# Transposing z by DMA instead of on the matrix engine, in a fused gated-scan and ternary block

## The chip, the cores and the metric

The kernel runs on one core of one Trainium2 chip. The metric is the device time of the whole program in microseconds. Three runs of the kernel before took 1382.36, 1384.09 and 1386.29 us; the median is 1384.09.

A core has five engines that run their own instruction streams in order and meet only at semaphores: PE (matrix multiply; its output lies in eight PSUM banks), VectorE (DVE), ScalarE (ACT), GpSimd (POOL) and SyncE (SP), which here only issues DMA transfers.

## What is computed

x has shape 2 x 8192 x 512, float32. All of it passes through two blocks with a residual each:

```python
x = x + layernorm(attn(layernorm(x)))
x = x + layernorm(ffn(layernorm(x)))

# attn(r): xn = layernorm(r, ln_w, ln_b)
#   alpha = sigmoid(xn @ W_alpha.T + b_alpha);  u = xn @ W_B.T + b_B
#   h[t] = alpha[t] * h[t-1] + u[t]              (scan along the 8192 rows)
#   y = h @ W_C.T + b_C + D * r
# ffn(z):  xh = z @ Hadamard(512)
#   scale = max(|xh|) / 7 by row;  xq = round(xh / scale) * scale
#   wq = ternary(weight) with one scale by row;  out = xq @ wq.T
```

## The kernel before

The rows are cut into 128 tiles of 128 rows (T = 128 partitions x 512 columns). A pipeline written out by hand works on many tiles at once: in beat s each engine does its part of tile s, of tile s-1 (t1), s-5 (t5), s-6 (t6), s-9 (t9), s-10 and so on up to s-16. The sequence inside a beat is the order of the lines in each engine's function `beat(k0, s)`, and every operation waits on a counting semaphore for its inputs and for its buffer to be free. `beats` writes beats 0 to 15 out, then runs a hardware loop (`Fori`) over 16 beats at a time for beats 16 to 127, and writes out the last 16 beats (17 on SP) for the drain. In the first ten beats `prepare(s)` adds the preparation of the weights.

What happens to a tile, with the engines and lines of the file before:

- Beat s: SP loads x into one of 16 slots of `xt` (L931); VectorE takes its mean and variance (bn_stats `st_x` L438, bn_aggr L448) and forms two variances plus epsilon, `ve_x` (L457, L459). GpSimd raises both to the power -0.5, `rs_x` (L871).
- t1: VectorE forms the bias `nb_x` (L382), the product `r1` of both roots (L403) and `er` (L421); ScalarE normalizes to `n1` (L737) and writes its fp16 high part (L756), GpSimd its low part (L859), and SP has the DMA engines transpose both, `nT` (L947). GpSimd forms `dx` = n1 * D for t2 (L851).
- t5: PE computes UU and AL (12 matmuls each, L561, three passes of high and low parts). ScalarE takes AL through the sigmoid into `al` (L771) and then scales UU in its bank (L777).
- t6: VectorE scans `hf` from al and UU (L378). ScalarE writes the fp16 high part of hf (L731), GpSimd the low part (L854). UU has one bank, so the next UU on PE waits for this scan.
- t9: PE computes YY from the parts and W_C (bias matmul L574 and 12 matmuls L579), in two banks in turn.
- t10: VectorE forms YY * gr + dx (L396), its statistics (L411, L426) and `ve_y` (L434); GpSimd the root `rs_y` (L862); VectorE `cy` (L468), `mu` (L476) and the residual sum x1 in place in xt (L480). ScalarE squares x1 + mu and sums by row, `ssz` (L782); this overwrites the YY bank.
- t11: VectorE `ve_z` (L390), GpSimd `rs_z` (L847), VectorE `nb_z` (L415), ScalarE the normalized z in `zb` (L760), GpSimd two butterfly stages of the Hadamard transform over the columns (L867, L868 into w1; L876, L877 into `w2`).
- t12: PE transposes w2 (float32, four 128x128 blocks) into the bank TB (L598). ScalarE writes TB's fp16 high part (L746), VectorE the low part (L443), both in `zT`. PE multiplies these by a 128x128 sign matrix: the rest of the transform, XH (L621, eight matmuls). VectorE takes the largest magnitude by row, `amx` (L488).
- t13: VectorE the step `qs` (L386) and its reciprocal `qi` (L400); ScalarE rounds (L742) and writes `q16` (L750); SP transposes it by DMA, `qT` (L943).
- t14: PE computes FF (four matmuls, L591). VectorE scales it (L429), takes statistics (L451, L473) and `ve_f` (L492); GpSimd the root `rs_f` (L880).
- t15: VectorE `mr_f` (L407) and `nb_f` (L462), ScalarE the shifted row in `ob` (L765), VectorE the final sum (L484). Beat s-16: SP stores it (L941).

PE's order in a beat is FF(t14), TB(t12), UU(t5), AL(t5), XH(t12), YY(t9). VectorE's begins with the scan and ends with x1, the final sum, amx and ve_f. SP's order is load, a wait for the low part of n1, store, qT, nT.

Of the kernel before, what the change touches and what calls it, by code (L numbers as in the profile page):

```python
# [21 lines left out]
ALU = mybir.AluOpType  # L22
# [11 lines left out]
TINY = 1e-30  # L34
W_TOP = 2.0 ** 14
# [9 lines left out]
def gated_scan_ternary_block(nc, x, Wa, ba, WB, bB, WC, bC, D, lw, lb, FW, ident, signs, out):  # L45
# [11 lines left out]
    with ExitStack() as ctx:  # L57
# [83 lines left out]
        top, gtop, ginv, Gp, btop = [one[:, n:n + 1] for n in range(5)]  # L141
# [7 lines left out]
        def turned(n):  # L149
# [10 lines left out]
        q_turned = [sem(f"q_turned{n}") for n in range(2)]  # L160
        (lw_loaded, ident_loaded, row_loaded, d_loaded, wc_loaded, fw_loaded, memset_done, prep_v, wl_done, w_scaled,
         w_turned, w_hi, w_lo, wlb_done, sums_done, norms_done, top_done, wc_hi, bnx_done, aggx_done, tx_done,
         powx_done, nbx_done, r1_done, er_done, gr_done, n1_done, hi1_done, lo1_done, AL_done, U_done,
         sig_done, uev_done, scan_done, hhi_done, hlo_done, dx_done, Y_done, yev_done, bny_done, aggy_done,
         ty_done, powy_done, x1_done, cy_done, mu_done, sqz_done, tz_done, powz_done, powf_done, nbz_done, z_done, bf1_done,
         bf2_done, T2_done, hi2_done, lo2_done, XH_done, amax_done, step_done, recip_done, q_done, q16_done, F_done,
         fev_done, bnf_done, aggf_done, tf_done, mrf_done, nbf_done, shift_done, final_done) = [sem(n) for n in (
            "lw_loaded", "ident_loaded", "row_loaded", "d_loaded", "wc_loaded", "fw_loaded", "memset_done", "prep_v",
            "wl_done", "w_scaled", "w_turned", "w_hi", "w_lo", "wlb_done", "sums_done", "norms_done", "top_done",
            "wc_hi", "bnx_done", "aggx_done", "tx_done", "powx_done", "nbx_done", "r1_done", "er_done", "gr_done",  # L170
            "n1_done", "hi1_done", "lo1_done", "AL_done", "U_done", "sig_done", "uev_done", "scan_done",
            "hhi_done", "hlo_done", "dx_done", "Y_done", "yev_done", "bny_done", "aggy_done", "ty_done",
            "powy_done", "x1_done", "cy_done", "mu_done", "sqz_done", "tz_done", "powz_done", "powf_done", "nbz_done",
            "z_done", "bf1_done", "bf2_done", "T2_done", "hi2_done", "lo2_done", "XH_done", "amax_done", "step_done",
            "recip_done", "q_done", "q16_done", "F_done", "fev_done", "bnf_done", "aggf_done", "tf_done", "mrf_done",
            "nbf_done", "shift_done", "final_done")]
# [37 lines left out]
        def _(dve):  # L214
            count = [0]
# [59 lines left out]
            def wc_scale():  # L275
# [704 lines left out]
```

## Time and profile before

| | |
|---|---|
| median of three runs | 1384.09 us |
| the profiled execution, its own time | 1386.26 us |
| its span (first to last instruction) | 1384.5 us |
| PE busy | 1273.3 us (92%) |
| VectorE busy | 1208.5 us (87%) |
| GpSimd busy | 1113.6 us (80%) |
| ScalarE busy | 936.9 us (68%) |
| mean granted clock of PE | 0.969 |
| DMA, share of 16 engines | 38.0% |

How to read it: a busy share is the time in which the engine has an instruction under way, over the span. The start-to-start distance of two neighbouring instructions is what an instruction costs its engine when nothing waits; its duration is longer, because the end of one overlaps the start of the next. The granted clock is PE's clock as a share of 2.4 GHz. A timeline row gives the start, the duration, the engine, the line and, in brackets, how long the engine had been idle before it and who released it.

### The profile page before, as it was taken

The page shows a single profiled execution, that of the slowest core. Times are in us where ns is not written, and L with a number is a line of the kernel's source. Part 1 is how long each engine was busy: PE and PEld are TensorE (multiplying, and loading weights), DVE is VectorE, ACT ScalarE, POOL GpSimd, SP SyncE. Part 2 cuts the span into 40 slices and gives each one's busy share as a digit, 9 for nine tenths or more (in the row PEclk, how much of TensorE's full clock was granted, in tenths as well). Part 3 has the DMA queues.
Part 4 walks back from the last instruction along what each step waited for, and adds up shares of the span by engine and source line. Part 5 has one row for each costly group of instructions (what it writes and reads, how often), then busy time and mean ns, then how long its engine had stood idle before and what let it go on. Part 6 is the DMA issues. An engine that isn't in the chain of part 4 may idle for free.

```text
span 1384.5 us, 25624 instructions
## 1 busy us (share of the span) xinstructions
PE 1273.3 (92%) x6732; PEld 644.9 (47%) x6856; DVE 1208.5 (87%) x3783; ACT 936.9 (68%) x1587; POOL 1113.6 (80%) x1438
## 2 busy tenths in 40 slices
PE   3269999999999999999999999999999999999973
PEld 2024545554555545554455545554455545555541
DVE  5485899998999989998999989998999989999896
ACT  4435677776777767776777767776777777777663
POOL 5455888888888888888888888888888888888662
PEclk8679999999999999999999999999999999999995
DMA  7021344343434443344344343434443444343122
GB/s 230 16 46 46 73 89 99 92 96 90 99 92 95 95 94 95 93 100 89 93 95 99 88 98 91 100 87 93 96 100 87 107 82 101 87 107 80 47 58 68
DMA packets 245918, 124.43 MB, mean 90 GB/s; under 512 B 210336, under 2 KB 210464, under 8 KB 245792
## 3 DMA queue, kind: packets, MB, share of 16 engines
q1 hardware_dynamic: 245792, 122.84, 38.0%
q8 instruction: 68, 1.11, 0.4%
q14 instruction: 58, 0.48, 0.1%
HBM read 38.90 MB, written 33.55 MB: 52 GB/s over the span
## 4 chain that ended last, share of the span: by engine, by line
PE 77%; DVE 6%; POOL 6%; issue 5%; DMA 3%; ACT 2%; SPq 0%; POOLq 0%; DVEq 0%; ACTq 0%
PE YY L579 21%; PE UU L561 21%; PE AL L561 20%; PE FF L591 7%; PE XH L621 3%; PE TB L598 3%; DMA qT<-q 3%; POOL n L859 1%; DVE hf L378 1%; POOL xt L805 1%; POOL hf L811 1%; POOL hT L854 1%; ACT n L737 1%; DVE FF L429 1%; DVE YY L396 0%
## 5 line engine op out<-in xcount | busy, mean ns | idle before, releaser
L561 PE MATMUL UU<-nT,WBT 128*128 128x512 f16 x1536 | 361.7, 386 | 41.7 <-issue 22.0
L579 PE MATMUL YY<-WCT,hT 128*128 128x512 f16 x1536 | 352.4, 379 | 6.5
L561 PE MATMUL AL<-nT,WaT 128*128 128x512 f16 x1536 | 352.8, 379 | 0.0
L561 PEld LDWEIGHTS UU<-nT,WBT 128*128 128x128 f16 x1536 | 150.9, 99 | 204.5 <-issue 34.5
L561 PEld LDWEIGHTS AL<-nT,WaT 128*128 128x128 f16 x1536 | 150.5, 98 | 182.3 <-issue 1.9
L579 PEld LDWEIGHTS YY<-WCT,hT 128*128 128x128 f16 x1536 | 150.3, 98 | 166.5
L851 POOL TENSOR_TENSOR dx<-n,Dbc 128x512 f32<-128x512 f32 x128 | 162.3, 1268 | 75.5 <-ACT n L737 50.3
L765 ACT ACTIVATE ob<-xt,nb_f 128x512 f32<-128x512 f32 x128 | 92.4, 722 | 177.7 <-DVE nb_f L462 177.7
L378 DVE TENSOR_TENSOR_SCAN hf<-al,hf,UU 128x512 f32<-128x512 f32 x120 | 153.5, 1279 | 47.7 <-ACT UU L777 27.0
L771 ACT ACTIVATE al<-AL,cols 128x512 f32<-128x512 f32 x128 | 99.4, 777 | 100.0 <-PE AL L561 100.0
L859 POOL TENSOR_TENSOR n<-n 128x512 f16<-128x512 f32 x128 | 150.4, 1175 | 20.0 <-ACT n L756 19.7
L854 POOL TENSOR_TENSOR hT<-hf,hT 128x512 f16<-128x512 f32 x128 | 148.3, 1158 | 18.9 <-ACT hT L731 18.8
L847 POOL TENSOR_TENSOR rs_z<-ve_z,pw 128x1 f32<-128x1 f32 x128 | 70.1, 548 | 101.6 <-DVE ve_z L390 101.4
L591 PE MATMUL FF<-ternT,qT 128*128 128x512 f16 x512 | 134.7, 386 | 18.1 <-DMA qT<-q 13.0
L731 ACT ACTIVATE hT<-hf 128x512 f16<-128x512 f32 x128 | 80.6, 629 | 104.4 <-DVE hf L378 104.4
L396 DVE SCALAR_TENSOR_TENSOR YY<-YY,gr,dx 128x512 f32<-128x512 f32 x128 | 97.0, 758 | 33.1 <-PE YY L579 32.6
L737 ACT ACTIVATE n<-xt,nb_x,rs_x 128x512 f32<-128x512 f32 x128 | 102.4, 800 | 12.0 <-DVE nb_x L382 11.9
L760 ACT ACTIVATE WC_raw<-xt,nb_z,rs_z 128x512 f32<-128x512 f32 x128 | 103.3, 807 | 0.0
L488 DVE TENSOR_REDUCE amx<-XH 128x1 f32<-128x512 f32 x128 | 88.2, 689 | 14.0 <-PE XH L621 8.6
L484 DVE SCALAR_TENSOR_TENSOR ob<-FF,rs_f,ob 128x512 f32<-128x512 f32 x128 | 95.0, 743 | 3.5 <-ACT ob L765 3.5
L742 ACT ACTIVATE qm<-XH,qi 128x512 f32<-128x512 f32 x128 | 87.7, 685 | 15.4 <-DVE qi L400 14.6
L867 POOL TENSOR_TENSOR w<-WC_raw 128x256 f32<-128x256 f32 x128 | 92.9, 726 | 4.2 <-ACT WC_raw L760 4.2
(140 smaller groups left out, 2414.3 us busy)
## 6 DMA issues: line engine op xcount, KB each, us to landing
xt<-in_L_attn_x_dram SPq DMA_DIRECT2D x128, 256.0 KB, 2.7
out_dram<-ob SPq DMA_DIRECT2D x128, 256.0 KB, 2.2
nT<-n SPq DMA_TRANSPOSE x128, 3.2
qT<-q SPq DMA_TRANSPOSE x128, 2.5
hf<-in_L_attn_W_alpha_w_dram SPq DMA_DIRECT2D x4, 256.0 KB, 5.0
hf<-in_L_attn_W_B_w_dram SPq DMA_DIRECT2D x4, 256.0 KB, 7.0
WC_raw<-in_L_attn_W_C_w_dram SPq DMA_DIRECT2D x1, 1024.0 KB, 8.1
FW_raw<-in_L_ffn_weight_dram SPq DMA_DIRECT2D x1, 1024.0 KB, 11.2
```

Source lines behind the costliest of these rows:

```text
L378: nc.vector.tensor_tensor_scan(hf[:, (t6 // G) % 2, t6 % G, :], al[:, t6 % 2, :], UU[:, :], start, ALU.mult, ALU.add).then_inc(scan_done, 1)
L396: nc.vector.scalar_tensor_tensor(out=YY[t10 % 2][:, :], in0=YY[t10 % 2][:, :], scalar=gr[:, t10 % SS, :], in1=dx[:, t10 % DXS, :], op0=ALU ...
L484: nc.vector.scalar_tensor_tensor(out=ob[:, t15 % OS, :], in0=FF[t15 % 2][:, :], scalar=rs_f[:, t15 % SS, :], in1=ob[:, t15 % OS, :], op0=A ...
L561: last = nc.tensor.matmul(bk[:, :], WT[:, wh, c, (a % G) * P:(a % G + 1) * P], nT[:, i_par, nh, c, :], start=p == 0 and c == 0, stop=p == ...
L579: last = nc.tensor.matmul(YY[n % 2][:, :], hT[:, par, hh, c, i * P:(i + 1) * P], WCT[:, wh, c, :], start=False, stop=c == C - 1 and hh == 1)
L591: last = nc.tensor.matmul(FF[t14 % 2][:, :], qT[:, t14 % 2, c * P:(c + 1) * P], ternT[:, c, :], start=c == 0, stop=c == C - 1)
L737: nc.scalar.activation(n1[:, t1 % 2, :], xt[:, t1 % XS, :], ACT.Identity, bias=nb_x[:, t1 % SS, :], scale=rs_x[:, t1 % SS, 0:1]).then_inc( ...
L760: nc.scalar.activation(zb[:, t11 % 2, :], xt[:, t11 % XS, :], ACT.Identity, bias=nb_z[:, t11 % SS, :], scale=rs_z[:, t11 % SS, :]).then_in ...
L771: nc.scalar.activation(al[:, t5 % 2, :], AL[:, :], ACT.Sigmoid, bias=bap[:, t5 % G:t5 % G + 1], scale=saA[:, t5 % G:t5 % G + 1]).then_inc( ...
L851: nc.gpsimd.tensor_tensor(dx[:, t2 % DXS, :], n1[:, t2 % 2, :], Dbc[:, :], ALU.mult).then_inc(dx_done, 1)
L854: nc.gpsimd.tensor_tensor(hT[:, (t6 // G) % 2, 1, t6 % G, :], hf[:, (t6 // G) % 2, t6 % G, :], hT[:, (t6 // G) % 2, 0, t6 % G, :], ALU.sub ...
L859: nc.gpsimd.tensor_tensor(n16[:, t1 % 2, 1, :], n1[:, t1 % 2, :], n16[:, t1 % 2, 0, :], ALU.subtract).then_inc(lo1_done, 1)
```

## The change

- z is no longer normalized before the butterflies. GpSimd's two stages read x1 (without its mean) straight from xt into w2. ScalarE then multiplies w2 by the root for z (scaled by 2^10) twice: once into the bank TB as float32 (`zs`), once as the fp16 high part in the new `z16`; VectorE subtracts for the low part in z16. SP has the DMA engines transpose z16 into `zT`. PE's four transposes and the evacuation of TB by ScalarE are gone; XH reads zT as before.
- The mean is taken out where x1 is formed: VectorE forms t_y = mean_y * rs_y + mean_x, ScalarE replaces xt by t_y - xt, and x1 is YY * rs_y minus that. cy, mu, nb_z, r1, mr_f and nb_f go; t_f replaces the last two. The squares no longer need a bias and run for t11.
- The roots for x (two columns), z and f stand in one four-column tile `ve` and one instruction on GpSimd raises them into `rs`; the root for y stays by itself.
- The orders in all engines are new. On ScalarE UU is scaled before the sigmoid of AL. SP's order is load, store, zT, qT, nT, with a wait for each one's own input and a semaphore increment ahead of each transpose.
- gr is formed from rs, er from gr and a new constant EGp (two more instructions in the preparation); two more memsets.

```diff
@@ VectorE, order of a beat
+                if live(k0, t13):
+                    wait(dve, XH_done, k0 + t13 + 1)
+                    nc.vector.tensor_reduce(amx[:, t13 % SS, :], XH[:, :], AX_X, ALU.max,
+                                            apply_absolute_value=True).then_inc(amax_done, 1)
+                if live(k0, t1):
+                    wait(dve, pows_done, k0 + t1 + 1)
+                    nc.vector.tensor_scalar(nb_x[:, t1 % SS, :], mv_x[:, t1 % SS, 0:1], rs[:, t1 % SS, 0:1], -1.0,
+                                            ALU.mult, ALU.mult).then_inc(nbx_done, 1)
...
+                if live(k0, t12):
+                    wait(dve, hi2_done, k0 + t12 + 1)
+                    wait(dve, zs_done, k0 + t12 + 1)
+                    nc.vector.tensor_tensor(z16[:, t12 % 2, 1, :], TB[:, :], z16[:, t12 % 2, 0, :], ALU.subtract).then_inc(lo2_done, 1)
+                if live(k0, t15):
+                    wait(dve, pows_done, k0 + t15 + 14 + 1)
+                    nc.vector.tensor_scalar(t_f[:, t15 % SS, :], mv_f[:, t15 % SS, 0:1], rs[:, (t15 + 14) % SS, 3:4], mv_x[:, t15 % SS, 0:1],
+                                            ALU.mult, ALU.subtract).then_inc(shf_done, 1)
...
+                    nc.vector.tensor_scalar(t_y[:, t10 % SS, :], mv_y[:, t10 % SS, 0:1], rs_y[:, t10 % SS, :], mv_x[:, t10 % SS, 0:1],
+                                            ALU.mult, ALU.add).then_inc(shy_done, 1)
...
+                if live(k0, t10):
+                    wait(dve, shifted_done, k0 + t10 + 1)
+                    nc.vector.scalar_tensor_tensor(out=xt[:, t10 % XS, :], in0=YY[t10 % 2][:, :], scalar=rs_y[:, t10 % SS, :],
+                                                   in1=xt[:, t10 % XS, :], op0=ALU.mult, op1=ALU.subtract).then_inc(x1_done, 1)
@@ PE
-                if live(k0, t12):
-                    wait(pe, bf2_done, k0 + t12 + 1)
-                    wait(pe, lo2_done, k0 + t12)
-                    for c in range(C):
-                        last = nc.tensor.transpose(TB[:, c * P:(c + 1) * P], w2[:, t12 % 2, c * P:(c + 1) * P], I128[:, :])
-                    last.then_inc(T2_done, 1)
...
                 if live(k0, t12):
-                    wait(pe, lo2_done, k0 + t12 + 1)
                     wait(pe, q_done, k0 + t12)
+                    pe.wait_ge(z_turned[t12 % 2], k0 * 8 + 16 * (t12 // 2 + 1))
@@ ScalarE
+                if live(k0, t12):
+                    wait(act, bf2_done, k0 + t12 + 1)
+                    wait(act, pows_done, k0 + t12 + 11 + 1)
+                    wait(act, lo2_done, k0 + t12)
+                    nc.scalar.activation(TB[:, :], w2[:, t12 % 2, :], ACT.Copy, scale=rs[:, (t12 + 11) % SS, 2:3]).then_inc(zs_done, 1)
+                if live(k0, t12):
+                    wait(act, z_turned[t12 % 2], k0 * 8 + 16 * (t12 // 2))
+                    nc.scalar.activation(z16[:, t12 % 2, 0, :], w2[:, t12 % 2, :], ACT.Copy, scale=rs[:, (t12 + 11) % SS, 2:3]).then_inc(hi2_done, 1)
...
+                if live(k0, t10):
+                    wait(act, shy_done, k0 + t10 + 1)
+                    nc.scalar.activation(xt[:, t10 % XS, :], xt[:, t10 % XS, :], ACT.Identity, bias=t_y[:, t10 % SS, :],
+                                         scale=-1.0).then_inc(shifted_done, 1)
@@ GpSimd
+                if live(k0, s) or live(k0, s - 14):
+                    if live(k0, s):
+                        wait(pool, tx_done, k0 + s + 1)
+                    if live(k0, s - 11):
+                        wait(pool, tz_done, k0 + s - 11 + 1)
+                    if live(k0, s - 14):
+                        wait(pool, tf_done, k0 + s - 14 + 1)
+                    nc.gpsimd.tensor_tensor(rs[:, s % SS, :], ve[:, s % SS, :], pw[:, 0:4], ALU.pow).then_inc(pows_done, 1)
@@ SyncE
+                if live(k0, z):
+                    wait(sp, lo2_done, k0 + z + 1)
+                    sp.sem_inc(z_begun, 1)
+                    sp.dma_start_transpose(zT[:, z % 2, :, :, :].rearrange("p h c t -> p (h c) t"),
+                                           z16[:, z % 2, :, :].rearrange("p h d -> p (h d)")).then_inc(z_turned[z % 2], 16)
                 if live(k0, q):
+                    wait(sp, q16_done, k0 + q + 1)
```

The new orders in full: VectorE amx(t13), nb_x(t1), scan(t6), qs(t13), low part of z(t12), t_f(t15), YY product(t10), er(t10), qi(t13), bn_y(t10), FF product(t14), bn_aggr y, ve_y(t10), bn_x(s), bn_f(t14), bn_aggr x, gr(t9), bn_aggr f, ve_x(s), t_y(t10), ve_z(t11), ve_f(t14), final(t15), x1(t10). ScalarE zs(t12), high part of z(t12), squares(t11), hf(t6), ob(t15), rounding(t13), n1(t1), q16(t13), n16(t1), UU(t5), shift(t10), al(t5). GpSimd butterflies(t11), dx(t2), low part of hf(t6), root y(t10), low part of n1(t1), the four roots.

## Rows read from the trace of the kernel before

**Rows 1.** Busy time in a steady stretch: window, length, PE, PEld, DVE, ACT, POOL, clock, DMA, GB/s.
```profile
400.00:450.00 50.00, 49.74 (x268) 25.25 (x272) 46.74 (x149) 36.90 (x63) 43.74 (x57) 1.00 0.40 93
```
**Rows 2.** Timeline of PE over one steady beat: start, duration, engine, line, what.
```profile
457.29 2.75 PE L561 MATMUL UU<-nT,WBT 128*128 128x512 f16 x12
459.88 2.75 PE L561 MATMUL AL<-nT,WaT 128*128 128x512 f16 x12
462.47 0.61 PE L621 MATMUL XH<-S,zT 128*128 128x128 f16 x8
463.13 2.75 PE L579 MATMUL YY<-WCT,hT 128*128 128x512 f16 x12
465.72 1.03 PE L591 MATMUL FF<-ternT,qT 128*128 128x512 f16 x4
466.59 0.60 PE L598 MATMUL TB<-I,WC_raw 128*128 128x128 f32 x4
467.02 2.75 PE L561 MATMUL UU<-nT,WBT 128*128 128x512 f16 x12
```
**Rows 3.** Timeline of PE: UU of beat 14 and of beat 132.
```profile
153.35 2.75 PE L561 MATMUL UU<-nT,WBT 128*128 128x512 f16 x12
...
1314.70 2.75 PE L561 MATMUL UU<-nT,WBT 128*128 128x512 f16 x12
```
**Rows 4.** Groups by line, whole span: busy us, mean ns of one | idle before.
```profile
L598 PE MATMUL TB<-I,WC_raw 128*128 128x128 f32 x512 | 77.7, 275 | 0.0
```
**Rows 5.** Timeline of VectorE in the same stretch.
```profile
456.93 0.20 DVE L403 TENSOR_SCALAR r<-rs_x 128x1 f32<-128x1 f32 x1
457.04 0.20 DVE L407 TENSOR_SCALAR mr_f<-mv_f,rs_f 128x1 f32<-128x1 f32 x1
457.16 0.69 DVE L411 BATCH_NORM_STATS2 st_y<-YY 128x6 f32<-128x512 f32 x1
457.77 0.20 DVE L415 TENSOR_SCALAR nb_z<-mu,rs_z 128x1 f32<-128x1 f32 x1
457.96 0.21 DVE L421 TENSOR_SCALAR er<-r 128x1 f32<-128x1 f32 x1
```
**Rows 6.** Groups by line, ScalarE, whole span; idle before and its releaser at the end.
```profile
L760 ACT ACTIVATE WC_raw<-xt,nb_z,rs_z 128x512 f32<-128x512 f32 x128 | 103.3, 807 | 0.0
...
L765 ACT ACTIVATE ob<-xt,nb_f 128x512 f32<-128x512 f32 x128 | 92.4, 722 | 177.7 <-DVE nb_f L462 177.7
```
**Rows 7.** Groups by line, GpSimd, from 400 to 450 us.
```profile
L854 POOL TENSOR_TENSOR hT<-hf,hT 128x512 f16<-128x512 f32 x6 | 6.9, 1158 | 0.0
...
L851 POOL TENSOR_TENSOR dx<-n,Dbc 128x512 f32<-128x512 f32 x5 | 6.3, 1265 | 2.9 <-ACT n L737 2.9
...
L871 POOL TENSOR_TENSOR rs_x<-ve_x,pw 128x2 f32<-128x2 f32 x5 | 3.5, 704 | 0.0
L862 POOL TENSOR_TENSOR rs_y<-ve_y,pw 128x1 f32<-128x1 f32 x5 | 2.7, 549 | 0.0
```
**Rows 8.** DMA issues, whole span: count, median us to landing.
```profile
nT<-n SPq DMA_TRANSPOSE x128, 3.2
qT<-q SPq DMA_TRANSPOSE x128, 2.5
```
**Rows 9.** Timeline around one pass of the loop: PE before it, VectorE and PE after.
```profile
319.30 2.75 PE L561 MATMUL UU<-nT,WBT 128*128 128x512 f16 x12
...
329.23 1.28 DVE L378 TENSOR_TENSOR_SCAN hf<-al,hf,UU 128x512 f32<-128x512 f32 x1 [3.35 <-issue]
...
330.57 2.76 PE L561 MATMUL UU<-nT,WBT 128*128 128x512 f16 x12
```
**Rows 10.** Timeline of VectorE: the scan of beat 9.
```profile
104.16 1.22 DVE L378 TENSOR_TENSOR_SCAN hf<-al,UU 128x512 f32<-128x512 f32 x1 [2.51 <-ACT UU L777]
```
**Rows 11.** Timeline of PE in the drain, beats 133 and 134.
```profile
1326.50 0.62 PE L621 MATMUL XH<-S,zT 128*128 128x128 f16 x8 [1.90 <-DVE zT L443]
...
1333.13 0.62 PE L621 MATMUL XH<-S,zT 128*128 128x128 f16 x8 [1.91 <-DVE zT L443]
```

More of the change, by code:

```diff
@@ L34 @@
 TINY = 1e-30
+TOP_FLOOR = 1e-15
 W_TOP = 2.0 ** 14
@@ L140, in gated_scan_ternary_block @@
         one = sb("one", [P, 8])
-        top, gtop, ginv, Gp, btop = [one[:, n:n + 1] for n in range(5)]
+        top, gtop, ginv, Gp, btop, iGp, EGp = [one[:, n:n + 1] for n in range(7)]
         b_left, b_part = ob[:, 3, :], ob[:, 2, :]
@@ L458, in beat @@
                                             EPS * EPS / N_SCALE ** 2, ALU.mult, ALU.add)
[L459 to L463 removed]
+                    nc.vector.tensor_scalar(ve[:, s % SS, 1:2], mv_x[:, s % SS, 1:2], EPS, None, ALU.add).then_inc(tx_done, 1)
@@ L482, in beat @@
                 if live(k0, t15):
                     wait(dve, shift_done, k0 + t15 + 1)
-                    nc.vector.scalar_tensor_tensor(out=ob[:, t15 % OS, :], in0=FF[t15 % 2][:, :], scalar=rs_f[:, t15 % SS, :],
-                                                   in1=ob[:, t15 % OS, :], op0=ALU.mult, op1=ALU.add).then_inc(final_done, 1)
-                if live(k0, t12):
-                    wait(dve, XH_done, k0 + t12 + 1)
-                    nc.vector.tensor_reduce(amx[:, t12 % SS, :], XH[:, :], AX_X, ALU.max,
-                                            apply_absolute_value=True).then_inc(amax_done, 1)
@@ L732, in beat @@
                                          ACT.Copy).then_inc(hhi_done, 1)
+                if live(k0, t15):
+                    wait(act, shf_done, k0 + t15 + 1)
+                    wait(act, stored[t15 % OS], k0 * (16 // OS) + 16 * (t15 // OS) + 16)
+                    nc.scalar.activation(ob[:, t15 % OS, :], xt[:, t15 % XS, :], ACT.Identity, bias=t_f[:, t15 % SS, :], scale=-1.0).then_inc(shift_done, 1)
+                if live(k0, t13):
+                    wait(act, recip_done, k0 + t13 + 1)
+                    wait(act, q16_done, k0 + t13)
+                    nc.scalar.activation(qm[:, :], XH[:, :], ACT.Copy, bias=ROUND, scale=qi[:, t13 % SS, :]).then_inc(q_done, 1)
                 if live(k0, t1):
@@ L855, in beat @@
                                             hT[:, (t6 // G) % 2, 0, t6 % G, :], ALU.subtract).then_inc(hlo_done, 1)
+                if live(k0, t10):
+                    wait(pool, ty_done, k0 + t10 + 1)
+                    nc.gpsimd.tensor_tensor(rs_y[:, t10 % SS, :], ve_y[:, t10 % SS, :], pw[:, 0:1], ALU.pow).then_inc(powy_done, 1)
                 if live(k0, t1):
```

239 lines of the change are left out of this document (87 added, 152 removed).

## Prediction

> **What bounds the kernel now.** I read the busy times of a steady stretch first. PE is busy 49.74 of 50 us at a granted clock of 1.00 (its 2.4 GHz level), VectorE 46.74, GpSimd 43.74, ScalarE 36.90, and the DMA engines 40% [rows 1]. Busy PE alone proves little, since a matmul's end is shown late: FF lasts 1.03 us, yet TB starts 0.87 after it [rows 2]. The order of PE's work over one beat does [rows 2]: UU, AL, XH, bias and YY, FF and TB start 2.59, 2.59, 0.66, 2.59, 0.87 and 0.43 us after one another with no idle time, and UU returns after 9.73 us. These six steps add up to 9.73, so PE is the limit of a steady beat and every other engine waits for it. From the UU of beat 14 to that of beat 132, the last one, 1161.35 us pass for 118 beats [rows 3]; 118 x 9.73 is 1148.1. The other 13.2 us are seven interruptions of 1.9, one at each pass of the 16-beat loop. The rest, 1384.5 - 1161.4 = 223 us, is the start (153) and the drain (70).
>
> **The change part by part.**
> *PE loses the four float32 transposes to TB.* From TB to the next UU is 467.02 - 466.59 = 0.43 us (0.437 over several beats) [rows 2]. The other five steps stay, so PE needs 9.73 - 0.44 = 9.29 us a beat. In the stretch from beat 12 to 132, where PE is back to back, that is 121 x 0.437 = 52.9 us. The profile's duration of one such transpose is 275 ns [rows 4]; four of these would be 1.10 us, but they overlap, and the step counts. (The Trainium skill, TensorE: Matmul & The Clock Gate, Part 4, also gives about 275 ns for a transpose in a kernel's context. An estimate by that figure would be 4 x 0.275 x 121 = 133 us gained; the trace's step of 0.43 disagrees with it as a price.)
>
> The gain counts only while nothing else needs over 9.29 us a beat. I place the new order on PE's clock, with 0 at FF's start: UU at 0.86, AL 3.45, XH 6.04, bias and YY 6.48, next FF 9.29.
>
> *VectorE.* r1, mr_f, nb_z, nb_f and the pair cy/mu go; t_y and t_f come: four small instructions fewer. Steps from one start to the next: r 0.11, mr_f 0.12, nb_z 0.19 [rows 5]; nb_f and mu I take at mr_f's 0.12, t_f at the same. 0.11 + 3 x 0.12 + 0.19 - 0.12 = 0.54 saved. Now 46.74 of 50 us is 9.1 of 9.73 a beat; the new work is 8.5, with 0.8 to spare under 9.29. Low part and final sum keep their kind, size and price. A wide instruction of one input steps by 0.61 (bn_y) [rows 5], the scan by 1.22 [rows 10], products I take at 0.7, a small one at 0.11. In the new order amx follows XH (6.04 + 0.66 = 6.7), then nb_x and the scan (7.4 to 8.7; UU needs it at 9.29 + 0.86 = 10.15, 1.4 to spare), low part of z to 9.4, the YY product at 9.5, when YY is done; then er and qi 0.2, bn_y 0.61, FF product 0.7, two small ones that wait for each other 0.25, bn_x and bn_f 1.2, eight small ones 0.9, final and x1 1.4: 9.5 + 0.7 + 5.3 = 15.5, and the next amx cannot start before 6.7 + 9.29 = 16.0. So at least 0.5 stays.
>
> *ScalarE* loses the normalized zb (0.81 [rows 6]) and zT's high part (TB's evacuation), and gains zs, the high part of z and the shift of xt. The shift has the form of ob's (0.72 [rows 6]); zs and the high part lie between 0.72 and zb's 0.81. 36.90 of 50 is 7.2 a beat; one operation net makes it 7.9 to 8.0. The wait before ob, 177.7/128 = 1.4 us a beat, shows where room is [rows 6]. A new wait stands late in its order: the shift waits for t_y, with only al behind it, and al cannot start before AL ends at 6.24. UU is now evacuated before al, while PE still computes AL.
>
> *GpSimd.* rs_x (two columns) takes 704 ns, rs_y (one) 549 [rows 7]: 155 ns a column. Four columns are not in the trace. Between one column's 0.55 and four times that, 2.2, I take 0.55 + 3 x 0.155 = 1.0, since the two-column row is the nearest. Three pow (0.70 + 2 x 0.55 = 1.8) become one of 1.0, so 43.74/50 x 9.73 = 8.5 becomes 7.7. At 2.2 us it would be 8.9, still under 9.29.
>
> *SyncE and DMA.* zT is a new transpose of nT's shape (eight 128x128 blocks, fp16); nT lands in 3.2 us, qT in 2.5 [rows 8]. The low part ends at 0.1, the transpose is issued behind it and lands at 3.4; XH needs it at 6.04: 2.6 us of cover. In SP's queue the load and store stand before it (both need final of the beat before, done 4 us earlier); qT (q16 ready at 3.1, landed 5.7, needed at 9.29) and nT (low part ready at 5.0, used beats later) stand behind it. Issuing costs 1.3 us for nT's kind, on SP, which is idle over half the beat. The DMA share grows from 40% of 9.73 (3.9 us) by at most nT's 3.2, to 7.1 of 9.29.
>
> *The loops through several engines.* (a) amx, nb_x, scan, low part, transpose, XH, amx: 0.61 + 0.11 + 1.22 + 0.06 + 0.61 + 0.1 + 3.2 + 0.66 = 6.6. (b) YY product, dx, low part of hf, pow of y, t_y, shift of xt, x1, amx, scan, low part of z, YY product: 0.7 + 1.27 + 1.16 [rows 7] + 0.55 + 0.2 + 0.8 + 0.7 + 0.61 + 0.11 + 1.22 + 0.06 + 0.61 + 0.12 = 8.1. Both stay under 9.29.
>
> *The seven passes of the loop.* VectorE then issues nothing for 3.35 us; the UU that was due at 319.30 + 9.73 = 329.03 starts at 330.57, 1.5 us late [rows 9], and some more is lost after. In the new order the pause falls before amx, where VectorE's 0.5 absorbs a part and the scan has 1.4 to spare: 3.35 - 0.5 - 1.4 = 1.45 each in place of 1.9, so 7 x 0.45 = 3 us gained (from 5 lost, if the z transpose is hit too, to 13 gained, if all vanish).
>
> *Start and drain.* In beats 6 to 9 the scan waits for UU's evacuation behind al [rows 10]; with UU first, 0.7 us (one ScalarE operation) goes from about three beats: 2 us. Two more scalar steps of the weights and two memsets cost 0.4 at most. In the drain four beats run in 6.63 us each (1333.13 - 1326.50) with PE waiting 1.9 for zT and VectorE full [rows 11]: without scan and bn_x the new list is 6.2, so 4 x 0.4 = 1.6. The last beats have the transpose in their loop instead of PE and ScalarE: I take 0 with bounds of 3 either way. Together 3 us.
>
> **Sum.** 52.9 + 3 + 3 = 59 us. The profiled execution took 1386.26 (its span and 1.8 around it), 2.2 above the median of the runs. 1386.3 - 59 = 1327 in its own terms, 1325 as a median.
>
> **The rivals.**
> *A, another engine paces at between 9.29 and 9.73.* VectorE has only 0.5 to 0.8 to spare and takes three new waits in order (high part, t_y's pow, the shift of xt). The YY product now waits 0.3 though PE was done; if each of the three adds 0.3 where I counted 0.1, and the low part of z with its two inputs half a microsecond, a beat is about 9.5: 121 x 0.21 = 25 given back, 1350. For: VectorE's 93%. Against: every wait laid out above ends early.
> *B, no change.* The freed time returns as PE's wait for the scan or for zT: a beat of 9.7, 1375 to 1388. It needs VectorE 1.2 us longer than its rows.
> *C, slower: the z transpose decides.* It has replaced a 0.43 us step on PE by a DMA inside loop (a), which is 3.4 us without the transfer. From a landing of 5.9 us XH waits; from 6.3 the beat is above 9.73, and each further microsecond costs 120 us. Twice nT's landing, 6.4, gives 9.8 a beat: 1384 + 8 = 1392, and more if load or store, issued 3 us before, are still under way. Against it: nT, the same shape, lands in 3.2 with qT just ahead of it. (The Trainium skill, VectorE: DVE Perf Modes, The three transpose paths, gives 1309 ns for a 128x128 block by DMA against 390 on TensorE and so speaks against this change. One block after another, an estimate is 8 x 1.31 = 10.5 us, loop (a) 13.9, some 500 us slower. The trace disagrees: eight blocks land in 3.2.)
> *D, the start.* The head has its own chain (weights, first pows); an order that hurts there costs at most some 10 us: 1335.
>
> **How the numbers follow.** Forecast, with D in its range: 0.74 (own range 1312 to 1336); A 0.14 (1336 to 1368); B 0.04; C 0.08. The predicted time is the forecast's, 1325. Below 1312 I leave 0.05; the range reaches into A up to 1350, with some 0.12 to 0.15 beyond. A measurement of this kernel can tell about 0.3% (4 us) from no change. Faster 0.88 (forecast and A), same 0.04 (B), slower 0.08 (C).
>
> **What would show it.** Right: no TB step on PE, UU returning every 9.29 us, PE still over 99% busy at clock 1.00, VectorE near 91% and waiting before amx for XH, zT landing in 3 to 3.5 us, no wait of XH for zT but at the loop's passes, the four-column pow near 1.0 us. Wrong: PE idle before UU (scan late), XH (transpose late) or YY, every beat. VectorE without any wait means A; XH waiting for the DMA means C; landings above 5.9 decide it.

## The result, and the profile after

The kernel after takes 1333.03 us in the median of four runs (1332.45 to 1334.04); its ratio to the kernel before is 0.9633, 95% interval 0.9616 to 0.965. The forecast was 1325, the range 1312 to 1350. The profiled execution spans 1331.2 us against 1384.5, so 53.3 us are to be explained where the sum had 59.

Busy times of the same steady stretch as [rows 1] (columns as there):

```profile
400.00:450.00 50.00, 49.84 (x260) 23.89 (x262) 48.57 (x135) 41.82 (x72) 41.91 (x50) 1.00 0.57 131
```

PE's timeline over one beat, to be held against [rows 2]:

```profile
448.57 1.03 PE L573 MATMUL FF<-ternT,qT 128*128 128x512 f16 x4
449.44 2.75 PE L543 MATMUL UU<-nT,WBT 128*128 128x512 f16 x12
452.02 2.75 PE L543 MATMUL AL<-nT,WaT 128*128 128x512 f16 x12
454.62 0.61 PE L597 MATMUL XH<-S,zT 128*128 128x128 f16 x8
455.06 0.38 PE L556 MATMUL YY<-bC,ones 128*128 128x512 bf16 x1
455.28 2.75 PE L561 MATMUL YY<-WCT,hT 128*128 128x512 f16 x12
457.87 1.03 PE L573 MATMUL FF<-ternT,qT 128*128 128x512 f16 x4
```

No TB step is left, FF returns after 9.30 us and nothing waits: PE still paces, 0.437 us a beat faster. The UU of beats 14 and 132, which answer to [rows 3], start at 150.22 and 1257.72, 1107.5 us apart. So the 118 beats and seven passes gained 53.8 us. The start gained 3.1 (150.22 for 153.35). The drain, from the last UU to the end, went from 69.8 to 73.5 and gave 3.7 back.

The priced parts, of the groups by line and of the DMA issues (last column: us to landing):

```profile
L861 POOL TENSOR_TENSOR rs<-ve,pw 128x4 f32<-128x4 f32 x142 | 144.7, 1019 | 58.7 <-DVE ve L466 55.2
```
```profile
zT<-z SPq DMA_TRANSPOSE x128, 3.0
```

The power of four columns takes 1.02 us and z's transfer lands in 3.0, as reckoned. VectorE was to have 8.5 us of work in a beat. By its busy share it has 48.57/50 x 9.295 = 9.03. Parts of one beat of its timeline:

```profile
458.74 0.27 DVE L406 TENSOR_SCALAR er<-gr,one 128x1 f32<-128x1 f32 x1
458.92 0.15 DVE L410 RECIPROCAL qi<-qs 128x1 f32<-128x1 f32 x1
458.99 0.68 DVE L413 BATCH_NORM_STATS2 st_y<-YY 128x6 f32<-128x512 f32 x1
459.77 0.76 DVE L418 SCALAR_TENSOR_TENSOR FF<-FF,qs,swbc 128x512 f32<-128x512 f32 x1
460.44 0.17 DVE L423 BATCH_NORM_AGGREGATE mv_y<-st_y 128x2 f32<-128x6 f32 x1
460.65 0.21 DVE L427 TENSOR_SCALAR ve_y<-mv_y,er 128x1 f32<-128x1 f32 x1
...
462.18 0.17 DVE L440 BATCH_NORM_AGGREGATE mv_x<-st_x 128x2 f32<-128x6 f32 x1
462.37 0.27 DVE L445 TENSOR_SCALAR gr<-rs,one 128x1 f32<-128x1 f32 x1
462.56 0.17 DVE L450 BATCH_NORM_AGGREGATE mv_f<-st_f 128x2 f32<-128x6 f32 x1
...
462.75 0.27 DVE L458 TENSOR_SCALAR t_y<-mv_y,rs_y,mv_x 128x1 f32<-128x1 f32 x1
462.93 0.14 DVE L462 TENSOR_SCALAR ve<-ssz 128x1 f32<-128x1 f32 x1
462.99 0.14 DVE L466 TENSOR_SCALAR ve<-mv_f 128x1 f32<-128x1 f32 x1
```

A merged instruction whose input and both scalars are pointers (er; "three pointers" below) steps by 0.18 us, not by the 0.11 or 0.12 of r and mr_f in [rows 5]. bn_y steps by 0.78 before the FF product, not by 0.61: the 0.19 that [rows 5] shows under nb_z has not gone with nb_z. The program makes er wait for the end of bn_y in the kernel before, and the FF product in the kernel after. From bn_y to that instruction it is 0.61 + 0.19 with nb_z in between and 0.78 without.

How fast VectorE goes when it is the one behind is seen right after a pass of the loop. Its amx in the kernel after, then in the kernel before:

```profile
317.10 0.69 DVE L368 TENSOR_REDUCE amx<-XH 128x1 f32<-128x512 f32 x1 [3.03 <-issue]
326.53 0.68 DVE L368 TENSOR_REDUCE amx<-XH 128x1 f32<-128x512 f32 x1
335.58 0.68 DVE L368 TENSOR_REDUCE amx<-XH 128x1 f32<-128x512 f32 x1
```
```profile
337.54 0.68 DVE L488 TENSOR_REDUCE amx<-XH 128x1 f32<-128x512 f32 x1
346.40 0.68 DVE L488 TENSOR_REDUCE amx<-XH 128x1 f32<-128x512 f32 x1
```

VectorE's own beat is 9.05 us after and 8.86 before (the latter from the one beat behind each pause, 8.86 or 8.87 at all six). The change made it 0.19 longer, where the prediction had 0.54 saved. It has 9.295 - 9.05 = 0.25 us to spare instead of 0.87, and runs behind for some seven beats after each pause.

At a pass, PE in the kernel after (for [rows 9]):

```profile
316.68 1.03 PE L573 MATMUL FF<-ternT,qT 128*128 128x512 f16 x4
319.16 2.76 PE L543 MATMUL UU<-nT,WBT 128*128 128x512 f16 x12 [1.45 <-DVE hf L384]
```

In all a pass costs (1107.5 - 118 x 9.295)/7 = 1.53 us against 1.85. The loop's 16 beats run seven times, so there are only six jumps back to its start, and in both kernels VectorE pauses six times; entering the loop costs 0.5 us before and nothing after, leaving it nothing in either. So one pause costs 1.8 us in the kernel after and 2.1 before. The division by seven is kept below, since it changes no total.

What PE waits for at a pause has changed. In the kernel before it is q's transfer:

```profile
329.20 1.03 PE L591 MATMUL FF<-ternT,qT 128*128 128x512 f16 x4 [1.30 <-DMA qT<-q]
```

In the kernel after it is the scan, 1.4 to 1.5 us at all six.

The drain in the kernel after (for [rows 11]), PE and then VectorE:

```profile
1277.06 0.61 PE L597 MATMUL XH<-S,zT 128*128 128x128 f16 x8 [3.44 <-DMA zT<-z]
...
1277.72 4.44 PE L561 MATMUL YY<-WCT,hT 128*128 128x512 f16 x12
```
```profile
1280.63 0.69 DVE L393 TENSOR_TENSOR z<-TB,z 128x512 f16<-128x512 f32 x1 [0.40 <-ACT z L712]
1282.20 0.76 DVE L402 SCALAR_TENSOR_TENSOR YY<-YY,gr,dx 128x512 f32<-128x512 f32 x1 [0.70 <-PE YY L561]
```

PE idles 3.4 us for zT, then the same twelve products last 4.44 us instead of 2.75, and VectorE waits 0.70 us for them. Two beats on it is 4.0 us, 4.78 and 1.61.

### The profile page after: what moved, and what is told of

The parts are those of the page before. It is cut to its first block, busy times and chain, and to the rows that moved or that the text cites. A ratio compares the mean times of both kernels' runs of the same rounds, so it can differ in the third digit from the quotient of the medians.

```text
span 1331.2 us, 24365 instructions
## 1 busy us (share of the span) xinstructions
PE 1220.3 (92%) x6280; PEld 585.3 (44%) x6344; DVE 1193.2 (90%) x3273; ACT 1018.8 (77%) x1715; POOL 1045.0 (79%) x1198
## 4 chain that ended last, share of the span: by engine, by line
PE 82%; DVE 7%; issue 5%; POOL 3%; ACT 2%; DMA 1%; DVEq 0%; POOLq 0%; SPq 0%; ACTq 0%
PE UU L543 24%; PE AL L543 23%; PE YY L561 23%; PE FF L573 7%; PE XH L597 4%; DVE hf L384 1%; PE YY L556 1%; POOL xt L786 1%; POOL hf L792 1%; DMA zT<-z 1%; POOL rs L861 1%; DVE YY L402 1%; ACT al L761 1%; DVE z L393 1%; DVE st_f L436 1%
## 5 line engine op out<-in xcount | busy, mean ns | idle before, releaser
L561 PE MATMUL YY<-WCT,hT 128*128 128x512 f16 x1536 | 356.1, 382 | 3.4
L861 POOL TENSOR_TENSOR rs<-ve,pw 128x4 f32<-128x4 f32 x142 | 144.7, 1019 | 58.7 <-DVE ve L466 55.2
L754 ACT ACTIVATE xt<-xt,t_y 128x512 f32<-128x512 f32 x128 | 92.5, 722 | 97.4 <-DVE t_y L458 97.2
L830 POOL TENSOR_TENSOR w<-xt 128x256 f32<-128x256 f32 x128 | 92.9, 726 | 40.2 <-DVE xt L473 40.2
L725 ACT ACTIVATE ob<-xt,t_f 128x512 f32<-128x512 f32 x128 | 92.4, 722 | 36.2 <-DVE t_f L396 35.9
L418 DVE SCALAR_TENSOR_TENSOR FF<-FF,qs,swbc 128x512 f32<-128x512 f32 x128 | 97.1, 758 | 19.3 <-PE FF L573 3.8
L734 ACT ACTIVATE n<-xt,nb_x,rs 128x512 f32<-128x512 f32 x128 | 102.7, 803 | 12.6 <-DVE nb_x L372 12.6
L750 ACT ACTIVATE UU<-UU,cols 128x512 f32<-128x512 f32 x128 | 95.5, 746 | 13.9 <-PE UU L543 13.8
L707 ACT ACTIVATE TB<-WC_raw,rs 128x512 f32<-128x512 f32 x128 | 87.7, 685 | 20.6 <-issue 13.3
```

What stands on the lines that cost most here:

```text
L418: nc.vector.scalar_tensor_tensor(out=FF[t14 % 2][:, :], in0=FF[t14 % 2][:, :], scalar=qs[:, t14 % SS, :], in1=swbc[:, :], op0=ALU.mult, op ...
L561: last = nc.tensor.matmul(YY[n % 2][:, :], hT[:, par, hh, c, i * P:(i + 1) * P], WCT[:, wh, c, :], start=False, stop=c == C - 1 and hh == 1)
L734: nc.scalar.activation(n1[:, t1 % 2, :], xt[:, t1 % XS, :], ACT.Identity, bias=nb_x[:, t1 % SS, :], scale=rs[:, t1 % SS, 0:1]).then_inc(n1 ...
L750: nc.scalar.activation(UU[:, :], UU[:, :], ACT.Identity, bias=bu[:, t5 % G:t5 % G + 1], scale=su[:, t5 % G:t5 % G + 1]).then_inc(uev_done, 1)
L861: nc.gpsimd.tensor_tensor(rs[:, s % SS, :], ve[:, s % SS, :], pw[:, 0:4], ALU.pow).then_inc(pows_done, 1)
```

## The experiments

All start from the kernel after. In each, "+" is against its 1333.03 us. One number serves throughout: the time from the UU of beat 14 to that of beat 132, less 118 steady beats, over seven, is what a pass costs. It comes from the profiled execution of each run, the times from the median of its runs.

**The four transposes put back.** In PE's beat, ahead of the bias product:

```
+ for c in range(C):
+     nc.tensor.transpose(YY[n % 2][:, c*P:(c+1)*P], I128[:, :], I128[:, :])
```

> The kernel after, with four float32 transposes of a 128x128 constant put back on TensorE in every beat, into the bank that the bias product of y then starts anew; their output is used by nobody. Theory (TensorE paces at no spare time, and what the change removed there is 0.437 us a beat): the beat goes from 9.295 to 9.73 us, the time to 1384 to 1388 us (+51 to +55). Rival (most of the gain came from the shorter path of z or the new orders, and TensorE would have hidden part of the transposes): less than +35 us.

Measured: 1396.39 us, +63 (ratio to before 1.0088, 1.0063 to 1.0114). The beats are 9.74, so 118 x 0.44 = 52 comes back as the theory has it, and the rival falls. But the time is some 13 us above the kernel before. The profiled execution, 7 us above this run's median, spans 16.9 us more than that of before: 11.6 lie between the two UUs, mostly at the passes, which cost 3.4 us each, and 5.7 in the drain, of which the kernel after has 3.7 too. PE at one of the passes, and the instruction queues of this kernel's page and of the page of the kernel after:

```profile
330.10 1.88 PE L575 MATMUL FF<-ternT,qT 128*128 128x512 f16 x4 [2.46 <-issue]
331.78 3.41 PE L543 MATMUL UU<-nT,WBT 128*128 128x512 f16 x12
```
```profile
q8 instruction: 68, 1.11, 0.4%
```
```profile
q8 instruction: 13, 0.21, 0.1%
```

At all six jumps back PE stands 2.2 to 2.5 us for nothing that the trace shows, and in five of them it comes back at the lower clock (here FF 1.88 for 1.03, UU 3.41 for 2.75). Only PE's code was edited, and q8 moved 55 blocks of 16 KB more, some nine for each jump back.

**As much PE time in fewer instructions.** The bias product three times over (2 x 0.216 us):

```
+ nc.tensor.matmul(YY[n % 2][:, :], ones16[:, :], bC16[:, :], start=True, stop=True)
+ nc.tensor.matmul(YY[n % 2][:, :], ones16[:, :], bC16[:, :], start=True, stop=True)
  nc.tensor.matmul(YY[n % 2][:, :], ones16[:, :], bC16[:, :], start=True, stop=False)
```

> The kernel after, with the bias product of y made three times over (the last one counts): 2 x 0.216 us more on TensorE a beat, as much as the four transposes of the first run, but in two instructions (and two loads of weights) instead of four. The run with the transposes lost 52 us by its beats of 9.74 and some 16 us more at the passes of the loop, where TensorE stood 2.46 us by 'issue' and the instruction queue q8 moved 68 blocks instead of 13. Theory (this loss hangs on the length of TensorE's loop body, 16 beats of 106 instructions, as before the change): with 102 a beat it is smaller or gone: the time +48 to +56 us on after and q8 near 13. Rival (the loss comes with any longer TensorE beat): +62 to +70 us.

Measured: 1383.04 us, +50.0. Beats of 9.73, passes of 1.05, q8 at 13. This is the price of what the change took from PE: 0.43 us a beat, or 118 x 0.432 = 51 us, less 3.3 at the passes, where VectorE now has 0.68 to spare, and 1.5 more in the start. With PE's beat of before, the new kernel takes the time of before (ratio 0.9999). The loss at the passes did not come with the longer beat. That it hangs on the length of the body is contradicted by the next run.

**PE's bias product left out.**

```
- nc.tensor.matmul(YY[n % 2][:, :], ones16[:, :], bC16[:, :], start=True, stop=False)
```

(the first of the twelve products behind it now starts the bank)

> The kernel after without TensorE's product that puts the bias of y into its bank (0.216 us a beat; the output then lacks this bias). From the runs before: behind a pass of the loop VectorE's own beat is 9.05 us against TensorE's 9.295. Theory (TensorE's beat falls to 9.08, VectorE's 9.05 stays beneath it, but then VectorE no longer makes up its pause at a pass of the loop, and each of the seven passes costs 3 us instead of 1.5): 118 x 0.216 = 25 less 7 x 1.5 = 10, so 13 to 18 us faster than after. Rival (spare time of VectorE large, as predicted): 23 to 27 us faster. Rival (VectorE's spare time is only the 0.16 us that it waits ahead of amx): 9 us or less.

Measured: 1332.13 us, -0.9. The theory fails. The last rival covers the number, but not by its mechanism: the beats did fall to 9.08 (118 x 0.215 = 25), and all of it went into the passes, (1107.0 - 1071.4)/7 = 5.1 us each. PE stands 1.5 to 1.9 us for nothing that the trace shows ahead of FF at all six jumps back. q8 stood at 67 blocks, with the shortest body of all (96 products and weight loads a beat). Two causes were mixed here, so they were parted:

**The bias product on 8 columns,** which keeps 98 products and weight loads a beat.

```
- nc.tensor.matmul(YY[n % 2][:, :], ones16[:, :], bC16[:, :], start=True, stop=False)
+ nc.tensor.matmul(YY[n % 2][:, 0:8], ones16[:, :], bC16[:, 0:8], start=True, stop=True)
```

(here too the first of the twelve products starts the bank)

> The kernel after with the bias product of y on 8 columns instead of 512, into a bank that the next product then starts anew (the output lacks this bias, as in the run without the product), so that TensorE's program keeps its 98 instructions a beat. In the run without the product the beats fell to 9.08 us, but each pass of the loop cost 6.3 us instead of 1.5, with q8 at 67 blocks instead of 13. Theory (those are two things: VectorE's own beat of 9.05 lets TensorE's fall show nearly whole in the steady beats, while the passes' loss came with the fetching of TensorE's instructions): q8 near 13, beats 9.10 to 9.15, passes 3 us: 118 x 0.17 = 20 less up to 10, so 8 to 18 us faster than after. Rival (VectorE, now the one behind, makes the passes dear by itself): within 4 us of after.

Measured: 1318.86 us, -14.2 (ratio 0.9532, 0.9515 to 0.9549), q8 at 13, beats of 9.10, passes of (1094.9 - 1073.8)/7 = 3.0, as the theory has it; the rival falls. (The 6.3 us that the expectation gives for a pass without the product is one pause read by itself; by the number used here it is 5.1.) VectorE's amx in most of a pass:

```profile
313.94 0.69 DVE L368 TENSOR_REDUCE amx<-XH 128x1 f32<-128x512 f32 x1 [3.08 <-issue]
323.38 0.68 DVE L368 TENSOR_REDUCE amx<-XH 128x1 f32<-128x512 f32 x1
332.43 0.68 DVE L368 TENSOR_REDUCE amx<-XH 128x1 f32<-128x512 f32 x1
...
368.63 0.68 DVE L368 TENSOR_REDUCE amx<-XH 128x1 f32<-128x512 f32 x1
```

It still runs at 9.05 six beats on: with PE at 9.10 it hardly makes up its pause of 3.1 to 3.6 us, so the pause shows whole (21 us in all, 3.5 for each of six). Between this run and the one before, PE's beat differs by 0.02 us, and the time by 13.3: that is what the 54 blocks on q8 go with, some 2 us a pass. PE never stands without a shown reason in this run's loop. Bodies of 96 and 106 products and weight loads a beat moved the extra blocks, of 98 and 102 not, so length alone is not the rule. What decides it stays open.

**One more wide instruction on VectorE.**

```
  nc.vector.bn_stats(st_x[:, s % SS, :], xt[:, s % XS, :]).then_inc(bnx_done, 1)
+ nc.vector.bn_stats(st_d[:, s % SS, :], xt[:, s % XS, :])
```

> The kernel after, with one more bn_stats of x a beat on VectorE, written to a place that nobody reads; the instruction steps 0.60 to 0.75 us. Theory read from the trace after (VectorE has a spare 0.16 us a beat in front of the step with amx, and no more): the beat grows by 0.45 to 0.6 us, the time by 50 to 70 us. Rival (what the prediction reckoned: 0.5 to 0.8 us of spare time before VectorE paces): 0 to +15 us.

Measured: 1385.87 us, +52.8. The whole gain of the change is gone for one instruction of 0.60 us, and the predicted spare time of 0.5 to 0.8 is refuted. Yet the reading behind "+50 to 70", a beat longer by 0.45 to 0.6, was not right either. Its beats, by amx:

```profile
437.83 0.68 DVE L369 TENSOR_REDUCE amx<-XH 128x1 f32<-128x512 f32 x1
447.34 0.68 DVE L369 TENSOR_REDUCE amx<-XH 128x1 f32<-128x512 f32 x1
```

9.51 is 0.46 above VectorE's own 9.05 and 0.215 above PE's. (The instruction steps by 0.60; bn_x ahead of it falls from 0.72 to 0.60, a wait that it fills.) The steady beats cost 118 x 0.215 = 25; the other half is passes, now 5.3 us each. That is more than VectorE's pause of 3.1 to 3.9: PE, idle behind the pause, comes back at the lower clock.

```profile
325.64 4.42 PE L545 MATMUL UU<-nT,WBT 128*128 128x512 f16 x12 [5.22 <-DVE hf L385]
```

Its UU lasts 4.2 to 5.3 us behind all six pauses instead of 2.75.

**Four small instructions with one pointer less.**

```
- t_f  = mv_f * rs_f - mv_x      + mv_f * rs_f - 0.0
- gr   = rs_0 * rs_1 * Gp         + rs_0 * rs_1 * 1.0
- er   = gr * EGp * gr            + gr * 1e-5 * gr
- t_y  = mv_y * rs_y - mv_x       + mv_y * rs_y - 0.0
```

(in short form; in each one of the two scalar operands becomes a constant)

> The kernel after, with the second scalar of four small VectorE instructions (t_f, er, gr, t_y) an immediate in place of a pointer; this leaves out the mean of x in both shifts, EGp and Gp, and the output is not the reference's. Theory (a merged instruction with three pointers steps 0.18 to 0.19 us and not the 0.11 or 0.12 that the prediction took; this is why VectorE's work fell by 0.07 us a beat and not by 0.54): their steps fall to about 0.12, VectorE's own beat behind a pass of the loop from 9.05 to 8.8, and the time by 0 to 3 us only, since TensorE paces. Rival (the step comes from something else, as the wait for the instruction ahead): the steps stay at 0.18.

Measured: 1329.80 us, -3.2 (the spans of the profiled executions differ by 1.0). VectorE behind a pass:

```profile
329.97 0.20 DVE L396 TENSOR_SCALAR t_f<-mv_f,rs 128x1 f32<-128x1 f32 x1
330.09 0.75 DVE L402 SCALAR_TENSOR_TENSOR YY<-YY,gr,dx 128x512 f32<-128x512 f32 x1
...
336.23 0.68 DVE L368 TENSOR_REDUCE amx<-XH 128x1 f32<-128x512 f32 x1
345.04 0.68 DVE L368 TENSOR_REDUCE amx<-XH 128x1 f32<-128x512 f32 x1
```

The steps are 0.12, the own beat is 8.81: 0.24 less from four pointers, 0.06 each. The theory holds. The 0.78 behind bn_y is as before, so that part of the longer beat is not the pointers'.

**z's transfer issued behind q's.** On SP:

```
- (ahead of qT)  sp.dma_start_transpose(zT ..., z16 ...)
  sp.dma_start_transpose(qT ..., q16 ...)
+ sp.dma_start_transpose(zT ..., z16 ...)
```

> The kernel after, with one edit: SyncE issues the transposing DMA of z behind that of q instead of ahead of it. Issue of z's transfer is then bound to q's product, about 3.1 us later and more; by the trace after it lands 2.9 us ahead of the products that need it. Theory (the cover of z's transfer is 2.9 us, and beyond it every microsecond shows in the beat): the beat becomes 10.2 to 11 us, the time +110 to +210 us. Rival (the transfer has more cover than the trace shows, since the ring of the beat can shift): under +20 us.

Measured: 1628.65 us, +296. The direction is the theory's, the size is not. SP, PE and VectorE in one beat:

```profile
471.50 1.20 SPq L920 DMA_TRANSPOSE qT<-q  x1
...
472.89 1.23 SPq L925 DMA_TRANSPOSE zT<-z  x1
...
476.33 0.61 PE L597 MATMUL XH<-S,zT 128*128 128x128 f16 x8 [1.85 <-DMA zT<-z]
...
476.97 0.69 DVE L368 TENSOR_REDUCE amx<-XH 128x1 f32<-128x512 f32 x1 [2.09 <-PE XH L597]
...
482.81 1.20 SPq L920 DMA_TRANSPOSE qT<-q  x1
```

Delay less cover was the wrong sum. The swap ties z of one tile to q of the tile before, and so closes a loop: qT to zT 1.39, zT to XH 3.44, XH to amx 0.64, amx to the next qT 5.84, in all 11.31 a beat, and most beats of the trace take 11.1 to 11.5. Some take 12.9 to 13.9: in the one from 533.17 us XH starts 5.4 us behind z's transfer instead of 3.4. Why is not shown. This is a form that rival C could have taken, one place away in SP's queue.

**ScalarE's old order, the gate ahead of UU.**

```
- UU's scaling ahead of the sigmoid          + behind it
```

> The kernel after, with ScalarE's two steps swapped back to the order of before: the sigmoid of the forget gate ahead of the scaling of the input. The scan that waits for the latter then starts 0.25 to 0.3 us later. Theory (VectorE has 0.16 us to spare a beat): 0.1 us a beat shows, +10 to +16 us, of it 1 to 2 us in the first beats. Rival (the scan does not wait for ScalarE in the steady beats, so that only the first beats see it): 0 to +3 us.

Measured: 1336.71 us, +3.7. The steady beat stays at 9.30, so VectorE does not pay there. UU of beat 14 is 3.5 us later (153.75), a pass costs 1.74 instead of 1.53. The rival was nearer; most of the swap's worth lies in the start. Both figures are from an execution of 1338.32 us, the slowest of four.

**The scan ahead of nb_x in the first 16 beats.** The two statements change places there.

> The kernel after, with the small step of x's normalization behind the scan in the first 16 beats alone, where it waits 3.37 and 3.18 us for GpSimd's power with the scan behind it. Theory (in the seventh beat the scan, and with it the next UU on TensorE, starts 2.3 us sooner, and about 1.5 to 2 us of it last to the steady beats): 1 to 2.5 us faster. Rival (ScalarE's al is as late, the gain is lost by the tenth beat): within 0.5 us.

Measured: 1331.95 us, -1.1 (spans -1.7). UU of beat 14 starts at 148.12, 2.1 sooner. The times of both kernels' runs overlap (1331.01 to 1333.82 against 1332.45 to 1334.04), so a gain is not shown.

**PE kept busy in the drain.** Ahead of XH in seven of the last beats:

```
+ if isinstance(k0, int) and k0 == TILES and 5 <= s < 12:
+     pe.wait_ge(sig_done, TILES)
+     for c in range(8):
+         nc.tensor.matmul(AL[:, :], WaT[:, 0, c % C, 0:P], nT[:, 0, 0, c % C, :], start=c == 0, stop=c == 7)
```

> The kernel after, with eight more products a beat on TensorE in seven of the last beats, between FF and XH, where it idles 1.6 to 4.4 us; they go to the idle bank of AL and nobody reads them. Theory (the lower granted clock behind these idle times, 4.44 and 4.78 us for the products of y instead of 2.75, is what VectorE waits 0.70 and 1.61 us for): both waits go, the last stretch is 2 to 4 us shorter. Rival (VectorE is the chain there through its own steps and the low part of z, the clock is beside it): within 1 us.

Measured: 1330.43 us, -2.6. PE in the beat shown above of the kernel after:

```profile
1273.71 1.89 PE L595 MATMUL AL<-nT,WaT 128*128 128x512 f16 x8
1277.33 0.61 PE L601 MATMUL XH<-S,zT 128*128 128x128 f16 x8 [1.73 <-DMA zT<-z]
1277.99 2.75 PE L561 MATMUL YY<-WCT,hT 128*128 128x512 f16 x12
```

The granted clock from 1265 to 1305 us rises from 0.87 to 1.00, both waits of VectorE are gone and the drain lasts 70.2 us instead of 73.5. (The Trainium skill, TensorE: Matmul & The Clock Gate, Part 1, has it that the slow clock is the default and activity lifts it; the run agrees, 4.44 us becoming 2.75.)

**The low part of z later in the drain.** In the last beats it goes behind bn_stats of y.

> The kernel after, with the low part of z done behind bn_stats of y in the last beats (from the sixth on), instead of ahead of the step with the difference. Theory (VectorE's beat of 7.5 us there holds a wait of 0.40 for z and one of 0.17 for its own bn_stats, both filled by this order): the last stretch is 2 to 4 us shorter. Rival (z's transfer is then issued later and XH with it, and the beat goes by that loop): 0 to 3 us longer.

Measured: 1346.09 us, +13.1. The theory falls, and the rival was right in kind, but took the price too low. PE waits for zT in every beat and the clock goes with it:

```profile
1282.63 1.01 PE L602 MATMUL XH<-S,zT 128*128 128x128 f16 x8 [4.84 <-DMA zT<-z]
```

These beats last 10.4 to 11.9 us instead of 7.5 to 8.7. In the drain z's transfer has no cover beyond VectorE's own list.

**Fill and scan first together.**

> The kernel after with two edits of the runs before together, both right in their output: the filling products on TensorE in the last beats (3 us shorter span) and the scan ahead of the small step in the first 16 beats. Theory (they lie at the two ends of the run and add up): 1327.5 to 1330 us, 3.5 to 5.5 us less than the kernel after. Rival: the start's part is lost, 1330 to 1331 us.

Measured: 1329.94 us in five runs (ratio 0.9608, 0.9594 to 0.9622), -3.1. It is 0.5 us below the kernel with the fill alone, and cannot be told from it. The start's part was lost in this execution: UU of beat 14 at 150.28. Between beats 6 and 9 the UU products last 2.76 to 5.3 us, differently in each run, as the clock happens to rise. So the scan's 2 us are not reliable. Both kernels are 0.2% faster than the kernel after (1329.43 to 1331.51 us in their runs, against 1332.45 to 1334.04).

## Why the prediction was right, point by point

- *PE's transposes, 52.9 us.* Right: 0.437 x 118 = 51.6 of it lie between the two UUs, the two beats before them are in the start's 3.1, and the run with the bias product tripled puts the same PE time back for 50.0. PE paces, at clock 1.00, with no wait. The step from one start to the next was the price, not the duration of 275 ns.
- *z's transfer.* Right: issued at 448.70 and landing 3.0 us on, it is 2.9 us early for XH at 454.62; 2.6 had been reckoned. (The Trainium skill, VectorE: DVE Perf Modes, The three transpose paths, has 1309 ns for a block by DMA; here eight land in 3.0 us, and the measurement decides.) C's arithmetic looked at the landing alone; the place in SP's queue matters as well, since a swap with qT makes a loop of 11.3 us.
- *VectorE's 0.54 saved.* Wrong, the one term of the beat that was far off: its own beat went from 8.86 to 9.05, and its busy share is 97%, where the prediction's own sign was "near 91%". The list to start from was 8.86 too, not the 9.1 of the busy share. Between forecast and measurement lie 0.73 us. The merged instructions were priced at mr_f's 0.12, but with a third pointer they step by 0.18, which is 0.24 over four (shown by taking the pointers off). And nb_z's 0.19 was counted as its cost, while it passed in the wait for bn_y, which the FF product now has. The new order has more of these waits: the aggregation of y steps by 0.21 for 0.09, with ve_y right behind it, that of x by 0.19 for 0.09, with gr behind it that waits for bn_f, and the final sum by 0.75 for 0.66, ahead of x1, which waits for ScalarE's shift (343.21 to 343.93 us, x1 at 343.96). Together these come to 0.74. All but the pointers is read from the two timelines, not tested. The forecast survived since PE's 9.295 is above 9.05, by 0.25 us a beat; with VectorE's terms this far off, that it did was in part luck. The run with 0.60 more on VectorE is rival A, and shows it at +52.8 instead of A's 25: A's sum left out that a VectorE which paces pays each pass in full, and PE's lower clock behind it.
- *Passes, 3 us.* 1.45 was expected and 1.53 came, from 1.85: 2.3 us gained. The sum was near for partly wrong reasons: VectorE has not the 0.5 that was to absorb a part, PE had waited for qT in the kernel before and not for the scan, and there are six pauses, not seven. The run with the bias product three times loses 7.3 us in all at them with PE's beat of before, where before lost 13.0 (0.5 of it on entering the loop); it has 13 blocks on q8 and before 68, so a part of the gain may be code that is no longer fetched. No run tests that.
- *Start, 1.4 and 0.9 of the transposes.* 3.1 came. UU ahead of al was worth 3.5 in the one execution compared, more than the 2 taken; nb_x, moved ahead of the scan, where it waits for the power of four columns, took back about 2 in another. That second edit had not been weighed. Neither size is firm, since the start's UU products fall differently in each run.
- *Drain, 1.6 and 0.4 of a transpose gained.* Wrong in sign: 3.7 lost. The list of 6.2 was taken as 6.63 of [rows 11] without scan and bn_x, but those beats of the drain had neither any more. VectorE's beat became 7.53, with 0.40 of it a wait for z's high part. And PE, idle for zT, fell to the lower clock: with the fill 3.3 of the 3.7 us came back on spans, 2.6 in the median.
- *GpSimd and ScalarE.* 41.91 and 41.82 of 50 are 7.8 us a beat each; 7.7 and 7.9 to 8.0 were expected.

In sum: 53.85 + 3.13 - 3.68 = 53.3 on spans, against 54.6 + 2.3 + 2.0 = 59. The drain, 5.7, is the whole of the gap (the start's 0.8 more and the passes' 0.7 less offset each other); the median lies a further 2 off because the profiled execution of before was above its median and that of after was not.

## What to carry to other kernels

When the bound engine is relieved, the next one's distance counts, and it is read from its beats when it is behind (right after a pause) rather than from its busy share: before the change the share gave 9.10 us where the pace was 8.86, and after it 9.03 where it was 9.05. An engine that paces pays each pause in full; in this kernel an overrun of 0.2 us a beat cost twice what the steady beats say. An order that puts an instruction right behind the one whose end it awaits adds a wait that no list of single prices shows. In a queue, look for what a new place ties together: a transfer behind another's producer can close a loop longer than any delay.

## What was not expected of the hardware

- A small VectorE instruction of 128x1 steps by 0.18 us where the input and two scalars are pointers, by 0.12 with one scalar pointer, by 0.06 with constants alone (455.26 to 463.05 us of the kernel after, and the run with four pointers fewer). Eight small instructions with steps of 1.07 us in all became four with 0.73; the pace rose in spite of that, by the waits of the new order (both sums from a beat behind a pause). (The Trainium skill, VectorE: DVE Perf Modes, Rules for kernel authors, advises for chained operations not to fuse for speed, but to keep their number low; here four fewer did take 0.34 us less, and the pace rose by 0.19 all the same.)
- The aggregation of 128x6 steps by 0.09 us before an instruction that does not need it, and by 0.21 before one that does; bn_stats of 128x512 by 0.60 and by 0.78 (335 to 347 us of both kernels' timelines, in beats behind a pause).
- An instruction queue can move 67 or 68 blocks in a run or 13, and two instructions fewer in a beat of 98 on PE brought the larger number on. That PE's loop body is then fetched anew at each jump back is the likely reading, not shown. A pass cost some 2 us more then, with PE standing for no shown reason. In the kernel before, with 68, PE does not stand so, and the cost was 1.85 in all, with 0.87 to spare on VectorE.
- Products that nobody reads can gain time: in the drain, PE's twelve products behind an idle time of 3.4 to 4.0 us took 4.44 and 4.78 us, and 2.75 once eight products that nobody reads stood in that gap.
